# Steps of the mixing stage put at other places of the attention loop, with two small neighbours moved along

**Profile.** One profiled execution on the slowest core, in us unless ns is written; L12 is line 12 of the kernel. 1 busy time (PEld: TensorE's weight loads), 2 busy tenths in 40 slices (PEclk: granted clock), 3 DMA queues, 4 the chain that ended last, 5 costly groups with the idle time before them and its releaser, 6 DMA issues.

```text
span 1026.9 us, 18556 instructions
## 1 busy us (share of the span) xinstructions
PE 954.7 (93%) x6528; PEld 884.2 (86%) x6528; DVE 679.9 (66%) x1206; ACT 475.6 (46%) x885; POOL 493.5 (48%) x412
## 2 busy tenths in 40 slices
PE   5799999999999999999998998989999999999970
PEld 4699999887998987998987997779999999999970
DVE  3855545769855769755779857875576655556544
ACT  3454543343233343233352335735566665666523
POOL 5676663435423555423656415701546544565463
PEclk9999999999999999999999999999999999999995
DMA  7647676666346464357354344620424333233054
GB/s 241 232 154 247 213 245 225 203 208 210 124 142 207 129 181 154 119 156 269 129 186 131 121 163 139 212 91 1 144 74 140 109 109 120 92 127 110 17 182 165
DMA packets 90509, 159.66 MB, mean 155 GB/s; under 512 B 9246, under 2 KB 41282, under 8 KB 90434
## 3 DMA queue, kind: packets, MB, share of 16 engines
q1 hardware_dynamic: 83842, 138.58, 41.5%
q0 software_dynamic: 6592, 20.08, 5.6%
HBM read 113.91 MB, written 45.76 MB: 155 GB/s over the span
## 4 chain that ended last, share of the span: by engine, by line
PE 77%; DVE 12%; issue 4%; ACT 2%; POOL 2%; DMA 2%; SPq 0%; DVEq 0%; POOLq 0%; ACTq 0%
PE proj_ps L854 19%; PE y_ps L1062 12%; PE val_ps L866 8%; PE proj_ps L1055 8%; PE y_ps L901 7%; PE mixed_ps L888 5%; PE mixed_ps L1055 4%; PE score_ps L1055 4%; PE score_ps L878 4%; PE val_ps L1062 2%; PE turn_ps L915 2%; DVE gated L1390 1%; DVE pre L1425 1%; DVE den L1465 1%; ACT square L1154 1%
## 5 line engine op out<-in xcount | busy, mean ns | idle before, releaser
L854 PE MATMUL proj_ps<-x,w_both 128*128 128x512 f32 x1152 | 295.8, 401 | 11.1 <-DVE x L1584 9.1
L854 PEld LDWEIGHTS proj_ps<-x,w_both 128*128 128x128 f32 x1152 | 209.3, 190 | 49.5 <-DVE x L1584 9.1
L722 POOL TENSOR_TENSOR sq_sum<-sq_sum,square 128x512 f32<-128x512 f32 x64 | 82.9, 1295 | 262.2 <-ACT square L1154 261.5
L1699 DVE TENSOR_TENSOR hid<-full,hid 128x320 fp32r<-128x320 f32 (+1 forms) x160 | 110.4, 703 | 99.2 <-ACT hid L1320 98.4
L1062 PE MATMUL y_ps<-w_p,hid 128*128 128x256 f32 x1152 | 152.4, 284 | 5.6 <-DVE hid L1699 5.6
L1062 PEld LDWEIGHTS y_ps<-w_p,hid 128*128 128x128 f32 x1152 | 147.0, 192 | 9.0 <-issue 4.6
L703 POOL TENSOR_TENSOR w_p<-w_stage,w_p 128x512 fp32r<-128x512 f32 x72 | 102.6, 1436 | 106.7 <-ACT w_p L1193 64.4
L1148 ACT ACTIVATE tanh_qk<-proj_ps 128x512 f32<-128x512 f32 x128 | 76.0, 597 | 107.0 <-PE proj_ps L854 107.0
L866 PE MATMUL val_ps<-w_both,x 128*128 128x256 f32 x768 | 104.3, 285 | 6.8 <-DVE v_sb L1372 6.8
L901 PE MATMUL y_ps<-wo_both,gated 128*128 128x256 f32 (+1 forms) x768 | 106.0, 288 | 3.3 <-POOL gated L725 3.3
L901 PEld LDWEIGHTS y_ps<-wo_both,gated 128*128 128x128 f32 x768 | 98.1, 190 | 8.6 <-POOL gated L725 5.0
(11 more groups left out here) (250 smaller groups left out, 1527.5 us busy)
## 6 DMA issues: line engine op xcount, KB each, us to landing
w_both<-w_parts SPq DMA_DIRECT2D x72, 512.0 KB, 4.5
w_stage<-in_w SPq DMA_DIRECT2D x36, 512.0 KB, 4.3
w_parts<-w_both SPq DMA_DIRECT2D x24, 512.0 KB, 4.8
w_both<-w_parts SPq DMA_DIRECT2D x48, 256.0 KB, 3.2
wo_both<-wo_parts SPq DMA_DIRECT2D x24, 512.0 KB, 5.3
w_stage<-in_wp SPq DMA_DIRECT2D x24, 256.0 KB, 4.9
slot_rows<-init_row POOLq DMA_DIRECT2D x8, 650.0 KB, 4.8
rows_in<-slot_rows SPq DMA_DIRECT2D x8, 650.0 KB, 4.2
```

Source lines behind the costliest of these rows:

```text
L854: m = nc.tensor.matmul(proj_ps[bank][:], w_slot[i][:, a:a + HD], x_parts[g][k][:, c, :], start=(n == 0), stop=(n == len(products) - 1))
L1699: v.tensor_tensor(rest, full[k % 4][:, 0:cols.stop - cols.start], lead.bitcast(F32), ALU.subtract) .then_inc(s["hid_rest"], 1)
```

**Starting point.**

| what | before |
|---|---|
| median of three runs | 1028.48 us (1028.25 to 1029.58) |
| the profiled execution's own time | 1028.78 us |
| its span | 1026.9 us |
| PE busy | 954.7 us (93%) |
| DVE busy | 679.9 us (66%) |
| ACT busy | 475.6 us (46%) |
| POOL busy | 493.5 us (48%) |
| chain that ended last | PE 77%, DVE 12%, issue 4%, ACT 2%, POOL 2%, DMA 2% |

**Computes.**

```
...
def step(kv, blk):                       # attention, blocks of 32 tokens
    o_inter = jnp.einsum('bhmd,bhde->bhme', qi * q_decay, kv)
    qk = jnp.einsum('bhmd,bhnd->bhmn', qi, ki) * diag_decay
    o_intra = jnp.einsum('bhmn,bhne->bhme', qk, vi)
    ...
out = norm_w * (out * jax.lax.rsqrt(var + EPS))
return jnp.einsum('bno,fo->bnf', gate * out, w_out)
...
def step(carry, kv_t):                   # WKV, the mixing
    no = jnp.maximum(o, u + kt)
    A = jnp.exp(o - no)
    E = jnp.exp(u + kt - no)
    y = (A * p + E * vt) / (A * q + E)
    no2 = jnp.maximum(w + o, kt)
    A2 = jnp.exp(w + o - no2)
    E2 = jnp.exp(kt - no2)
    return ((A2 * p + E2 * vt, A2 * q + E2, no2), y)
...
x = _layernorm(x + attention(x))
x = _layernorm(x + wkv(k=x, v=ctx))
x = _layernorm(x + experts(x) + 0.2 * shared(x))
```

**Change tried.** The steps get places by a table instead of by their rank; some steps that did two things are split in two (`den_kept` and `den_new`, `num_kept` and `new_kept` and `num_new`, `quot0` of its own, and `exps` and `exps_d` on ScalarE). The copy of a group's finished sums out of PSUM (`y_out`) goes from place 0 to place 1 of the first pair. The rests of the first shared weights go from pairs 1 to 4 to the pairs 1, 4, 6 and 7; `split_x2(0)` and `split_wu(0)` go from the ends of pairs 2 and 4 to the places of `key1` and behind `quot3`.

```diff
--- before.py
+++ after.py
@@ -66,9 +66,10 @@
 
 
 PLACES = 4
-STEPS = ("ms sum1 stats1 x1 key0 key1 top diff keep_arg exp_args keep_arg_d exp_args_d new_terms num den den_kept "
-         "num_kept num_new quot1 quot2 quot3 mix0 mix1 x2 x2T0 x2T1 logits choice places").split()
-PLACE = {name: n for n, name in enumerate(STEPS)}
+PLACE = dict(ms=0, sum1=2, stats1=3, x1=4, key0=5, key1=6, top=7, diff=8, keep_arg=8, exp_args=9, keep_arg_d=10, exp_args_d=10,
+             exps=11, exps_d=12, new_terms=12, num=12, new_kept=13, den=14, den_kept=15, den_new=16, num_kept=16, quot0=17, quot1=18,
+             quot2=19, num_new=20, quot3=20, mix0=22, mix1=23, x2=24, x2T0=25, x2T1=26, logits=27, choice=28, places=30)
+STEPS = list(PLACE)
 assert max(PLACE.values()) < PLACES * NP
 
 
@@ -285,6 +286,8 @@
         SENT = 16 * K * GB
         TURNS = 3
 
+        W1_PAIRS, WD_PAIR = (1, 4, 6, 7), 5
+
         BLOCKS = [("shared", g) for g in range(NG)] + [("expert", e) for e in range(E)]
         NB = len(BLOCKS)
         LAST_UNIT = NB * UNITS - 1
@@ -339,9 +342,9 @@
 
         LATE = dict(
             PE=dict(ms=2, key0=6, key1=6, mix0=21, mix1=21, x2T0=24, x2T1=24, logits=25, places=27),
-            ACT=dict(key0=6, key1=6, keep_arg_d=7, new_terms=9, x2T0=24, x2T1=24, logits=25),
+            ACT=dict(key0=6, key1=6, keep_arg_d=7, exps=9, exps_d=9, x2T0=24, x2T1=24, logits=25),
             DVE=dict(ms=2, sum1=2, stats1=3, x1=4, top=6, diff=6, keep_arg=7, exp_args=7, new_terms=9, den=10, den_kept=11,
-                     num_kept=11, num_new=12, quot1=15, quot2=17, quot3=19, mix0=21, mix1=21, x2=22,
+                     den_new=11, num_kept=11, new_kept=12, num_new=12, quot0=13, quot1=15, quot2=17, quot3=19, mix0=21, mix1=21, x2=22,
                      logits=25, choice=25, places=27),
             POOL=dict(ms=2, stats1=3, mix1=21))
         assert set().union(*LATE.values()) <= set(STEPS)
@@ -730,10 +733,9 @@
                     if r == 0 and split_out:
                         split_wo(g * NP + hp + 1)
                     if ahead and r == 0:
-
-                        if 1 <= hp <= QUARTERS:
-                            rest_w1(0, hp - 1)
-                        if hp == QUARTERS + 1:
+                        if hp in W1_PAIRS:
+                            rest_w1(0, W1_PAIRS.index(hp))
+                        if hp == WD_PAIR:
                             rest_wd(0)
                     mixing(2 * r + 1)
 
@@ -1171,8 +1173,8 @@
                         nc.scalar.activation(keep_d[:, half_], diff[:, half_], ACT.Relu, bias=mixu_sb[:, c:c + 1])
                         nc.scalar.activation(new_d[:, half_], diff[:, half_], ACT.Relu, scale=-1.0, bias=neg_mixu[:, c:c + 1])\
                           .then_inc(s["clamped"], 1)
-                for n, (when, keep, new) in enumerate((("keep_arg_d", keep_e, new_e), ("new_terms", keep_d, new_d))):
-                    if ("new_terms" if late else when) in now:
+                for n, (when, keep, new) in enumerate((("exps", keep_e, new_e), ("exps_d", keep_d, new_d))):
+                    if ("exps_d" if late else when) in now:
                         if late and n:
                             act.wait_ge(s["clamped"], CC)
                         else:
@@ -1223,9 +1225,9 @@
                 if split:
                     lead_wo(it + 1)
                 if ahead:
-                    if 1 <= hp <= QUARTERS:
-                        lead_w1(0, hp - 1)
-                    if hp == QUARTERS + 1:
+                    if hp in W1_PAIRS:
+                        lead_w1(0, W1_PAIRS.index(hp))
+                    if hp == WD_PAIR:
                         lead_wd(0)
                 mixing(1)
                 tanh(3 * it + 3, "proj1", tanh_g[1][:], proj_ps[1][:], "proj1_free")
@@ -1287,7 +1289,7 @@
             def group(g, last):
                 for hp in range(NP):
                     def step(place):
-                        if hp == place == 0:
+                        if hp == 0 and place == 1:
 
                             y_out(g - 1)
                         mixing(g - 1, steps_at(PLACES * hp + place))
@@ -1466,16 +1468,19 @@
                 if "den_kept" in now:
                     dve.wait_ge(s["exps_done"], 2 * m + 2)
                     link(v.tensor_tensor(keep_e[:], keep_d, den[:, 0:GL], ALU.mult))
+                if "den_new" in now:
                     link(v.tensor_tensor(keep_e[:], keep_e[:], new_d[:], ALU.add))
                 if "num_kept" in now:
-                    v.tensor_tensor(mix[:], keep_d, num[:, 0:GL], ALU.mult)
+                    link(v.tensor_tensor(mix[:], keep_d, num[:, 0:GL], ALU.mult))
+                if "new_kept" in now:
+                    dve.wait_ge(s["exps_done"], 2 * m + 2)
+                    link(v.tensor_tensor(diff[:], new_d[:], ctx_sb[:], ALU.mult))
                 if "num_new" in now:
-                    link(v.tensor_tensor(diff[:], new_d[:], ctx_sb[:], ALU.mult))
                     i = v.tensor_tensor(mix[:], mix[:], diff[:], ALU.add)
                     if late:
                         link(i)
 
-                for n, when in enumerate(("num_new" if late else "num_kept", "quot1", "quot2", "quot3")):
+                for n, when in enumerate(("quot0", "quot1", "quot2", "quot3")):
                     if when in now:
                         part = slice(n * GL // 4, (n + 1) * GL // 4)
                         i = v.reciprocal(keep_e[:, part], keep_e[:, part])
@@ -1618,7 +1623,7 @@
                 m = v.tensor_copy(wd_p[i][:].rearrange("p c x -> p (c x)"), zeros_b[:, 0:CC * P])
             m.then_inc(s["low_ready"], 1)
 
-            GROUP_LINKS = 30
+            GROUP_LINKS = 31
             start = chain.n
             dve.wait_ge(s["pool_const"], 19)
             with dve.Fori(1, NP - 1) as hp:
@@ -1629,12 +1634,14 @@
             def group(g, last):
                 chain.at(start + GROUP_LINKS * (g - 1))
                 for hp in range(NP):
-                    pair(g, hp, lambda place: mixing(g - 1, steps_at(PLACES * hp + place)), ends=last and hp == NP - 1)
-                    if last and hp == 2:
-                        split_x2(0)
-                    if last and hp == 4:
-                        dve.wait_ge(s["sign_done"], 3)
-                        split_wu(0)
+                    def step(place):
+                        mixing(g - 1, steps_at(PLACES * hp + place))
+                        if last and PLACES * hp + place == PLACE["quot3"] + 1:
+                            dve.wait_ge(s["sign_done"], 3)
+                            split_wu(0)
+                        if last and PLACES * hp + place == PLACE["key1"]:
+                            split_x2(0)
+                    pair(g, hp, step, ends=last and hp == NP - 1)
                 assert chain.n == GROUP_LINKS, chain.n
 
             with dve.Fori(1, NG - 1) as g:
```

**After the run.** New time over old: 0.9863, so faster.

The changed kernel takes 1013.42 us (median of four runs, 1013.36 to 1017.78) against 1028.37 us before (four runs): the ratio is 0.9863 with a 95% interval of 0.984 to 0.9886. It is 15 us faster, and the forecast of 1018 us (1013 to 1024) was 4.6 us too cautious; the time lies close to the lower end of that range. Three of the four runs lie within 0.1 us of each other; the fourth, at 1017.78 us, had a lower mean granted clock (0.979, the others 0.984 to 0.986).

A forecast was written before the change was run, and what follows sets the result against it. TensorE was taken to bound the attention loop, its gaps coming from VectorE arriving late. From 1028.5 us, 10 us in the loop and 0.5 us outside were subtracted, giving 1018 us, range 1013 to 1024 us.

The forecast's parts named there:

- the double steps: Attention loop: two mixing steps that each did two things are halved, leaving only short ones ahead of the masks; no separate size.
- the three waits: Attention loop, TensorE: mixing product for its mask, value projection for its bank, output product for gated rest; 6.3 + 3.1 + 2.7 us.
- the whole prize in the loop: Attention loop: the listed waits, 12.1 us, are all there is to gain, about 4 us for each of three mixed groups.
- the 10: Attention loop: 10 of the 12.1 us of waits saved, since nearly all moved steps should fit in TensorE's lead.
- something that "adds": Last mixed group: the token split, and a stretched product while GpSimd makes the weights' rests, add to VectorE's lateness; no separate size.
- a product was stretched to 3.38 us: Last mixed group, VectorE: a product takes 3.38 us while GpSimd also makes the weights' rests.
- The clamp: Attention loop: the clamp of the exponents, longest step left ahead of a mask, keeps part of its wait; no size given.
- the other side: Loop: heaped steps and exponentials ahead of the values' tanh open 5 us waits per group; 1031 us; slower chance 0.07.
- half a microsecond: Outside the loop: only the first reciprocal of the late mixing moves, worth perhaps half a microsecond.

**Why the forecast had the right side and too small a size.**

**The main cause.** The kernel is 15 us faster, at 1013.42 us, chiefly because the attention loop, from the first mixed group to the last pair, takes 428.50 us instead of 440.75 us. VectorE's longest mixing steps (the residual sum of 2.70 us, and a product and a sum of the numerator of 1.24 and 2.20 us) no longer stand directly ahead of the mask that the next product of TensorE waits for, and in the last group GpSimd's weight rests no longer stand among the scattered rows. TensorE's idle time in that stretch fell from 11.89 to 2.65 us. With the numerator's second product and its sum put back ahead of a mask (and the denominator's two parts together, which cost next to nothing), 4.60 us of the 12.25 came back; with the residual sum put back there (and with it the copy of the finished sums, which gave nothing by itself), 2.85 us; with the weight rests put back, 3.91 us, 1.38 us of them with a fallen clock. These figures are not shares of one whole: group by group they make 2.03 of 3.44 us, 2.87 of 3.08 and 6.47 of 5.73. So in the first group 1.41 us are left that none of these runs took back, chiefly in one half pair (the time from one value projection of TensorE to the next) that went from 7.0 to 5.9 us (see the double steps below), and in the last group the parts overlap. The token split is worth about 1.0 us there, by the difference between the run with the rests, both splits and the copy put back (4.92 us in the last group) and that with the rests alone put back (3.92 us); it is 1.5 us if the half pair in which the clock had fallen in both runs is left out.

**Where the bound lies.** The forecast said that TensorE is the bound in the loop and that its gaps come from VectorE being late at the mask, at the value bank and, by way of GpSimd, at the gated rest. That held: the three waits fell from 12.1 to 2.5 us.

**The size of the prize: the term that failed.** The forecast took the listed waits of 12.1 us as the whole prize in the loop, about 4 us a group, and 10 us as saved. Of these waits 11.3 us lay in the stretch measured here (3.0, 3.0 and 5.3 us by groups), and the loop gained 12.25 us, more than the whole list, with 2.65 us of idle time still there. The idle time saved, 9.24 us, is close to the 10; what was missing is that a wait costs more than its recorded gap. The other 3.01 us are busy time of the same matmuls. With the residual sum put back ahead of a mask, a recorded gap of 0.73 us made that half pair 0.98 us longer: products that follow without a gap overlap by 0.16 us, and the mixing product after a gap takes 1.16 us, not 1.05. The division into gap and busy time is not sharp, since ends of matmuls are modelled: with the numerator's pair put back nearly all of the 4.60 us, 4.43 us, showed as gap. The start-to-start times of half pairs are the safe measure.

**The double steps.** The forecast counted both halved doubles as gains. One is: the numerator's second product and its sum ahead of a mask cost 1.41 to 1.53 us in each group. The other is not: the denominator's two parts put together again, at a place ahead of the value scaling, changed the half pair behind them by -0.47, 0.41 and 0.27 us. The 7.0 us that this half pair took in the kernel before (5.90 us with the change) therefore have another source. In its trace the scan of the numerator, 2.31 us, stood ahead of the mask of the same pair and the whole row of steps behind it ran late; that was read from the trace and not run by itself.

**The weights.** The forecast named GpSimd's rests in the last group as something that "adds". They are the larger part there: put back alone they cost 3.91 us. But in the old table the rests, the splits and the copy, all moved, gained only 0.98 us together in that group, and the new table without these moves 0.81 us. The two parts of the change need each other: in the last group TensorE still waited 3.3 us for the gated rest with the new table alone, and 1.9 us for the mask and 1.8 us for the gated rest with those moves alone. One reading of the forecast was wrong. It said that a product was stretched to 3.38 us while GpSimd made a weight rest. In the trace of the kernel before that rest ended at 545.62 us and the product began at 546.95 us; what ran beside it on GpSimd were a sum of squares and a gated rest. With the weight rests moved away the product still takes nearly as long (3.22 us in the chain). What the move freed is GpSimd's queue: with the rests put back, TensorE waited 2.6 us once for a gated rest behind one of them and two scattered rows.

**The clamp and the other side.** That the clamp of the exponents keeps part of its wait was right: that half pair takes 12.76 us before and after, 0.36 us over the undisturbed 12.40, though its recorded gap is only some 0.1 us. The slower case, with new waits of 5 us per group from heaped steps and from the exponentials, did not come: with the last sum and the last reciprocal at one place the half pair grew by 0.01 us, with three steps at the second exponents by 0.07 and 0.18 us in the first two groups. One new delay did come, 0.6 us in each group (5.76 us against 5.16). There TensorE waits 0.34 us for a gated rest of GpSimd that takes 3.15 us, while VectorE's first scan runs beside it (its lines stand in the last section).

**Outside the loop.** The forecast had half a microsecond there; the two profiled spans differ by 3.15 us outside the loop. The moved reciprocal is 1.04 us of it, with the reciprocal alone put back. Of the rest, 1.37 us arose at the start, in code that the change leaves alone, and most of the remainder behind the loop is a fall of the clock that one profiled execution had and the other had elsewhere. These parts are not shown to belong to the change. So of the 15 us some 13.3 us, 12.25 and 1.04, are traced to it; that the measured time came to the very end of the forecast's range was in part luck.

**What to carry to other kernels.**

When work is slotted into another engine's loop, list how much room each slot has ahead of the wait it feeds, and place steps by length, not in even order: here a product and a sum ahead of a mask cost some 1.5 us per group, and two such steps at a place with more room next to nothing. Treat the queue of the helper engine in the same table, since the weight rests of 3.3 us each, put back on GpSimd, took 3.92 of the 5.73 us that the last group had gained. Price a wait of TensorE by start-to-start times of the loop, not by the sum of the recorded gaps.

**What the runs showed of the hardware that was not expected.**

**Two-input steps of VectorE and GpSimd stretch each other.** In the loop VectorE was busy 323.70 us before (517 instructions) and 310.67 us after (515). Part of that is how long the same steps take beside GpSimd. The kernel before shows one case, first on VectorE's timeline, then on GpSimd's:

```profile
241.32 1.22 DVE L1468 TENSOR_TENSOR keep_e<-top,den 128x1024 f32<-128x1024 f32 x1
```
```profile
241.59 2.09 POOL L725 TENSOR_TENSOR gated<-gated_full,gated 128x512 fp32r<-128x512 f32 x1 [1.69 <-DVE gated L1390]
```
GpSimd's subtraction started while VectorE's product ran and took 2.09 us, where it takes 1.28 us in the quiet; VectorE's next sum, at 242.57 us, then started while the subtraction ran and took 2.18 us instead of 1.21. Its end, 244.75 us, is 1.07 us behind GpSimd's end at 243.68 us. The Trainium skill, in "SBUF — State Buffer", section "Who interferes with whom", says that a VectorE instruction with two inputs in SBUF contends with a GpSimd instruction that reads SBUF, and that the later one waits for the earlier; the trace agrees, with these four times. The half pair that the change made 0.6 us longer shows it too, on the timelines of VectorE, GpSimd and TensorE of the changed kernel:

```profile
201.15 2.34 DVE L1438 TENSOR_TENSOR_SCAN top<-step_w,key 128x1024 f32<-128x1024 f32 x1
```
```profile
201.41 3.15 POOL L728 TENSOR_TENSOR gated<-gated_full,gated 128x512 fp32r<-128x512 f32 x1
```
```profile
204.62 1.70 PE L903 MATMUL y_ps<-wo_both,gated 128*128 128x256 f32 x12 [0.34 <-POOL gated L728]
```
GpSimd's subtraction ends at 204.56 us, 1.07 us behind the scan's end at 203.49 us. So a step at another place can cost by the GpSimd instruction beside it and not by its own length. No run here isolated what this alone is worth, and how much of the 13 us of VectorE's busy time it explains is not shown.

**The granted clock fell behind some gaps and not behind others.** With the weight rests put back, the busy times by stretch read (columns: stretch, its length, then busy time and instructions of PE, PEld, DVE, ACT, POOL, then the granted clock, DMA share and GB/s):

```profile
540.00:543.00 3.00, 0.50 (x3) 0.07 (x1) 3.00 (x3) 0.60 (x1) 2.99 (x3) 1.00 0.38 90
543.00:544.60 1.60, 1.51 (x12) 1.51 (x13) 1.56 (x2) 0.00 (x0) 0.04 (x1) 1.00 0.24 79
544.60:546.00 1.40, 1.40 (x9) 1.40 (x8) 0.79 (x1) 0.00 (x0) 0.00 (x0) 0.50 0.00 0
546.00:547.40 1.40, 1.40 (x8) 1.40 (x8) 0.00 (x0) 0.00 (x0) 0.00 (x0) 0.50 0.00 0
```
The clock was at its lower level, 1.2 GHz of 2.4, for some 3 us behind a gap of 2.6 us, and that half pair was 1.38 us longer. Behind a gap of 2.1 us it fell in the kernel before (0.71 from 673 to 676 us); with the first reciprocal of the late mixing put back it did not fall behind the same gap (1.00 from 661 to 667 us). Behind one of 2.5 us it fell with the change (0.57 from 627 to 629 us), and behind the same one, at 2.6 us, it did not with that reciprocal put back (1.00 from 628 to 632 us). At the start, in code that all kernels share, it fell in some profiled executions: it was 0.83 from 40 to 50 us in the kernel before, whose start took 1.37 us longer, and 1.00 with the change. Each such fall moves a single run by about a microsecond, which is why the parts of this loop were measured by half pairs and not by whole times.
